# Graph attention over 4096 nodes: one exponential for a whole row of scores, transposes half a step later, value products in two runs of four quads

**Trace summary.** The page is one execution under the profiler, slowest core; times in us unless marked ns, Lnnn a source line. Parts: engine busy times, 40 slices in busy tenths (PEclk is TensorE's granted clock), DMA queues, the critical chain, the costliest instruction groups (busy, mean ns, idle before and its releaser), DMA issues.

```text
span 2121.6 us, 36635 instructions
## 1 busy us (share of the span) xinstructions
PE 2062.3 (97%) x14080; PEld 1463.5 (69%) x14080; DVE 1756.0 (83%) x3583; ACT 1343.5 (63%) x1651; POOL 699.6 (33%) x384
## 2 busy tenths in 40 slices
PE   8999899979999999999899999999999999999997
PEld 3444588858888888887566666666666666666664
DVE  5998889967888888886788888888888888888885
ACT  0000277844444554552588888888888888888886
POOL 1333233220000000003544454544545446454421
PEclk9999999999999999999999999999999999999999
DMA  9888899957776777765522232222322223222200
GB/s 364 314 301 294 290 337 350 366 199 258 279 263 248 274 265 253 264 203 174 191 78 63 88 95 61 85 59 92 95 61 84 59 93 95 61 80 63 94 11 6
DMA packets 104621, 366.64 MB, mean 173 GB/s; under 512 B 9088, under 2 KB 31104, under 8 KB 100352
## 3 DMA queue, kind: packets, MB, share of 16 engines
q1 hardware_dynamic: 103680, 362.20, 49.4%
q0 software_dynamic: 768, 2.10, 0.3%
HBM read 353.78 MB, written 10.49 MB: 172 GB/s over the span
## 4 chain that ended last, share of the span: by engine, by line
PE 81%; DVE 10%; POOL 3%; ACT 2%; issue 2%; DMA 1%; SPq 1%; DVEq 0%; ACTq 0%; POOLq 0%
PE turned L792 21%; PE sums L809 11%; PE pair L773 11%; PE pair L608 10%; PE turned L671 5%; PE turned L680 5%; PE sums L680 5%; DVE low L1236 3%; PE pair L575 3%; PE pair L573 3%; PE pair L574 3%; DVE score L1463 2%; PE sums L818 1%; POOL rstd L1071 1%; POOL var_e L1069 1%
## 5 line engine op out<-in xcount | busy, mean ns | idle before, releaser
L792 PEld LDWEIGHTS turned<-ident,score 128*128 128x128 f32 x4096 | 458.6, 142 | 195.7 <-issue 105.7
L792 PE MATMUL turned<-ident,score 128*128 128x128 f32 x4096 | 588.6, 279 | 1.7 <-ACT probt L1028 1.6
L1019 ACT ACTIVATE score<-score,negmax 128x2048 f32<-128x2048 f32 x256 | 515.0, 2012 | 27.4 <-DVE negmax L1513 27.4
L1028 ACT COPY probt<-turned 128x512 f32<-128x512 f32 x704 | 396.0, 588 | 125.7 <-PE turned L792 122.7
L773 PE MATMUL pair<-keys,qs 128*128 128x512 f32 x1024 | 369.2, 442 | 5.5 <-DVE qmax L1463 3.1
L1471 DVE COPY probt<-turned 128x512 f32<-128x512 f32 x320 | 220.4, 689 | 133.1 <-PE turned L792 132.9
L1069 POOL TENSOR_SCALAR var_e<-mv 128x2 f32<-128x2 f32 (+1 forms) x48 | 40.1, 835 | 879.2 <-DVE mv L1405 460.9
L1463 DVE CUSTOM_DVE_ANT_0 score<-pair,mask 128x1024 f32<-128x1024 f32 x256 | 311.4, 1218 | 10.9 <-PE pair L773 7.8
L1463 DVE CUSTOM_DVE_ANT_0 score<-pair,xb 128x1024 f32<-128x1024 f32 x256 | 311.8, 1218 | 10.2 <-PE pair L773 8.7
L809 PE MATMUL sums<-probt,xa 128*32 128x256 f32 x4096 | 300.2, 388 | 0.0
L1126 POOL TENSOR_SCALAR mask<-rows 128x1024 bf16<-128x1024 f32 x64 | 233.2, 3644 | 99.6 <-DMA rows<-in_adj_rows 95.8
(11 more groups left out here) (139 smaller groups left out, 2737.2 us busy)
## 6 DMA issues: line engine op xcount, KB each, us to landing
raw<-in_adj_cols SPq DMA_DIRECT2D x128, 1024.0 KB, 5.2
rows<-in_adj_rows SPq DMA_DIRECT2D x32, 2048.0 KB, 7.5
cols<-in_adj_cols SPq DMA_DIRECT2D x128, 512.0 KB, 4.7
rows<-in_adj_rows SPq DMA_DIRECT2D x128, 512.0 KB, 4.6
qs<-q_dram SPq DMA_DIRECT2D x128, 64.0 KB
q_dram<-q_out SPq DMA_DIRECT2D x8, 512.0 KB, 4.8
rest_in<-rest_dram SPq DMA_DIRECT2D x16, 256.0 KB, 2.7
xa<-in_x SPq DMA_DIRECT2D x4, 512.0 KB, 10.8
```

What stands on the lines that cost most here:

```text
L792: mm = pe.transpose(turned[slot][:, m * P:(m + 1) * P], score[s % 2][:, t * P:(t + 1) * P], ident[:, :])
L1019: act.activation(score[s % 2][:, m], score[s % 2][:, m], ACT.Exp, bias=negmax3[:, s % 2:s % 2 + 1], accum_out=den3[:, h, half_, i:i + 1]). ...
L1028: act.copy(probt[:, 4 * q:4 * q + 4, i * P:(i + 1) * P], turned[take[s % STEPS, q][1] % 2][:, :].rearrange("p (m n) -> p m n", m=4))\
```

**Timings so far.**

| what | value |
|---|---|
| measured time, median of 3 runs | 2127.29 us (2124.14 to 2127.32) |
| the profiled execution: its own time, its span | 2123.39 us, 2121.6 us |
| busy over the span: PE, DVE, ACT, POOL | 97%, 83%, 63%, 33% |
| busy in 1400 to 1600 us (inside the last stage): PE, DVE, ACT | 199.71, 171.14, 171.32 of 200 us |
| granted TensorE clock there | 1.00 of full speed |
| exponential of 2048 columns (L1019), and the reading of its sum behind it | 2.012 us, 0.194 us |

**Reference program.**

```python
def _layernorm(x, axis=-1, eps=1e-05):
    m = jnp.mean(x, axis=axis, keepdims=True)
    v = jnp.var(x, axis=axis, keepdims=True)
    return (x - m) / jnp.sqrt(v + eps)
...
        def _transformer_conv(x, adj, Wq, bq, Wk, bk, Wv, bv, Ws, bs, Wb):
            n = x.shape[0]
            q = (x @ Wq + bq).reshape(n, H, C)
            k = (x @ Wk + bk).reshape(n, H, C)
            v = (x @ Wv + bv).reshape(n, H, C)
            attn = jnp.einsum('nhc,mhc->hnm', q, k) / np.float32(np.sqrt(C))
            mask = adj == 0.0
            neg = jnp.where(mask[None], -jnp.inf, attn)
            m = jnp.max(neg, axis=-1, keepdims=True)
            all_inf = jnp.isneginf(m)
            e = jnp.where(mask[None], 0.0, jnp.exp(neg - jnp.where(all_inf, 0.0, m)))
            denom = jnp.sum(e, axis=-1, keepdims=True)
            alpha = e / jnp.where(denom == 0.0, 1.0, denom)
            out = jnp.einsum('hnm,mhc->hnc', alpha, v)
            out = jnp.transpose(out, (1, 2, 0)).reshape(n, C * H)
            x_r = x @ Ws + bs
            beta = jax.nn.sigmoid(jnp.concatenate([out, x_r, out - x_r], axis=-1) @ Wb)
            return beta * x_r + (1.0 - beta) * out
...
    x = _layernorm(x + _L0_gnn_ref(L0_gnn_t, x, adj, ...), axis=-1)
    x = _layernorm(x + _L1_gnn_ref(x, adj, L1_gnn_kernel, L1_gnn_bias), axis=-1)
    x = _layernorm(x + _L2_gnn_ref(L2_gnn_t, x, adj, ...), axis=-1)
    x = _layernorm(x + _L3_gnn_ref(x, adj, L3_gnn_Wq, L3_gnn_bq, ...), axis=-1)
```

**Change tried.** The exponential of a tile is one instruction over 4096 columns where there were two over 2048, with one sum where there were two, and ScalarE issues it ahead of the copies of the previous tile's quads 4 to 7. The transposes of quad 0 and up wait for the whole row; quad 3 is transposed at the end of its step instead of at the start of the next. The value products of a head stand in two runs of four quads (quads 0 to 3 in an odd step, 4 to 7 in the even step after it) instead of six runs of one or two quads. On VectorE the copies of quads 5 and 7 stand one quarter later.

```diff
--- before.py
+++ after.py
@@ -226,7 +226,7 @@
         dot_o = sb("dot_o", [P, D], F32, l3)
         qmax3 = sb("qmax3", [P, 2, NQ + 1], F32, l3)
         negmax3 = sb("negmax3", [P, 2], F32, l3)
-        den3 = sb("den3", [P, HEADS, 2, HT], F32, l3)
+        den3 = sb("den3", [P, HEADS, HT], F32, l3)
         dsum = sb("dsum", [P, HEADS, HT], F32, l3)
         dinv = sb("dinv", [P, HEADS, HT], F32, l3)
         dots = sb("dots", [P, 5, HT], F32, l3)
@@ -778,8 +778,8 @@
 
                 sg = STEPS * jj + s
                 for q in quads:
-                    if q % 4 == 0:
-                        pe.wait_ge(exp3, 2 * sg + q // 4 + 1)
+                    if q == 0:
+                        pe.wait_ge(exp3, sg + 1)
                     who, n = order(jj, s, q)
                     if who == "act":
                         slot = take[s % STEPS, q][1] % 2
@@ -836,32 +836,23 @@
                     if tile(jj, HT * (h - lag)):
                         values(jj, h - lag, quads)
 
+                natural = i == 0 and tile(jj, HT * (h - 2))
                 scores(0)
-                turns(2, (3,))
-                if i == 1:
-                    products(1, (0, 1))
                 turns(2, (4,))
                 if i == 0:
-                    products(2, (6,))
-                turns(2, (5,))
+                    products(2, range(4, QUADS))
+                else:
+                    products(1, range(4))
                 scores(1)
-                if i == 0:
-                    products(2, (7,))
-                if i == 1:
-                    products(1, (2,))
-                turns(2, (6,))
+                turns(2, (5, 6))
                 scores(2)
-                if i == 1:
-                    products(1, (3,))
                 turns(2, (7,))
                 turns(1, (0,))
                 scores(3)
                 turns(1, (2,))
-                if i == 0 and tile(jj, HT * (h - 2)):
+                if natural:
                     head_natural(jj, h - 2)
-                turns(1, (1,))
-                if i == 1:
-                    products(1, (4, 5))
+                turns(1, (1, 3))
 
             pe.wait_ge(pp_act, PPA * NC)
             pe.wait_ge(pp_dve, PPD * NC)
@@ -1010,14 +1001,12 @@
             lagged(act, NC, 1, project)
 
 
-            def exps(jj, s, half_):
+            def exps(jj, s):
                 sg = STEPS * jj + s
                 h, i = divmod(s % STEPS, HT)
-                if half_ == 0:
-                    act.wait_ge(max3, sg + 1)
-                m = slice(half_ * N // 2, (half_ + 1) * N // 2)
-                act.activation(score[s % 2][:, m], score[s % 2][:, m], ACT.Exp, bias=negmax3[:, s % 2:s % 2 + 1],
-                               accum_out=den3[:, h, half_, i:i + 1]).then_inc(exp3, 1)
+                act.wait_ge(max3, sg + 1)
+                act.activation(score[s % 2][:, :], score[s % 2][:, :], ACT.Exp, bias=negmax3[:, s % 2:s % 2 + 1],
+                               accum_out=den3[:, h, i:i + 1]).then_inc(exp3, 1)
 
             def out_of_psum(jj, s, quads):
                 for q in quads:
@@ -1032,7 +1021,7 @@
             def step3(jj, s):
                 h, i = divmod(s, HT)
                 if tile(jj, s - 1):
-                    exps(jj, s - 1, 0)
+                    exps(jj, s - 1)
                 if i == 0 and tile(jj, HT * (h - 2)):
                     gg = HEADS * jj + h - 2
                     act.wait_ge(pv_mm, gg + 1)
@@ -1041,7 +1030,6 @@
                 if tile(jj, s - 2):
                     out_of_psum(jj, s - 2, range(4, QUADS))
                 if tile(jj, s - 1):
-                    exps(jj, s - 1, 1)
                     if isinstance(jj, int) and (jj, s) == (0, 1):
                         projections_over(act)
                     out_of_psum(jj, s - 1, range(4))
@@ -1485,19 +1473,18 @@
                 gg, hd = HEADS * jj + h - 2, (h - 2) % HEADS
                 if live:
                     masked(jj, b, s, 0)
-                out(2, 5)
                 if group:
-                    dve.wait_ge(exp3, 2 * HT * (gg + 1))
-                    dve.scalar_tensor_tensor(dsum[:, hd, :], den3[:, hd, 0, :], 1e-30, den3[:, hd, 1, :],
-                                             ALU.max, ALU.add).then_inc(dinv_chain, 1)
+                    dve.wait_ge(exp3, HT * (gg + 1))
+                    dve.tensor_scalar(dsum[:, hd, :], den3[:, hd, :], 1e-30, None, ALU.max).then_inc(dinv_chain, 1)
                 if live:
                     masked(jj, b, s, 1)
                 if group:
                     dve.wait_ge(dinv_chain, 2 * gg + 1)
                     dve.reciprocal(dinv[:, hd, :], dsum[:, hd, :]).then_inc(dinv_chain, 1)
-                out(2, 7)
+                out(2, 5)
                 if live:
                     masked(jj, b, s, 2)
+                out(2, 7)
                 out(1, 2)
                 if group:
                     dve.wait_ge(head_nat, gg + 1)
```

**Forecast.** The prediction took a loop over ScalarE, TensorE and VectorE to bound the last stage: about 17.7 us a head against 16.66, some 65 us over 64 heads, plus 10 us for residual work, so 2202 us, range 2145 to 2245.

**Effect.** Run time went up by 3.6%.

| | before | after |
|---|---|---|
| measured time, median of 4 runs | 2125.72 us (2124.13 to 2127.32) | 2201.03 us (2200.72 to 2202.04) |
| ratio, 95% interval | | 1.0355 [1.0337, 1.0373] |
| profiled execution: its own time, its span | 2123.39 us, 2121.6 us | 2202.04 us, 2200.0 us |

The change makes the kernel 75 us slower. Times are compared between executions at a granted clock of 0.99; one execution, of the kernel with the whole exponential alone, had 0.65 and took 2936.75 us, and its time is left out.

What follows compares the result with a forecast made beforehand.

Steps and rivals of the forecast that it cites:

- a loop over three engines through the whole exponential: Last stage: exponential and ScalarE copies, TensorE's transposes and scores, VectorE's copy and maximum close a loop of 8.3 to 8.9 us.
- a head grow from 16.66 to 17.7 us: Last stage, one odd and one even step together: about 17.7 us against 16.66, some 65 us over 64 heads.
- The whole exponential, 3.9 us, holds quad 0 back in every step: Start of the loop: quad 0 cannot be transposed before the whole exponential has ended, 3.72 + 0.19 = 3.9 us.
- Odd steps take 8.9 us, because quad 6 must be emptied after quad 4: Odd steps: ScalarE must empty quads 4 and 6, 0.59 us each, before quad 0 is transposed; 8.9 us in all.
- Even steps take 8.3 us, and 0.4 to 0.7 us more for VectorE's copy of quad 7: Even steps: 3.9 + 0.6 + 0.9 + 2.9 = 8.3 us, plus 0.4 to 0.7 for quad 7's copy before quad 2.
- VectorE's residual work finds less slack, 10 us more: VectorE in the last stage: residual work, twice a chunk, finds less slack and adds 10 us to the kernel.
- TensorE bounds the stage, and what it saves turns into waits: Last stage: TensorE bounds it before, 24 steps in 200 us, 8.33 each; what the change saves there becomes waits.
- the other outcome that the forecast named: Last stage: shorter handovers, TensorE stays the limit, 1.1 us a head saved, 2057 us; faster by over 0.2%, chance 0.09.

**Why the time was predicted rightly, and where its steps were wrong.**

The kernel took 2201.0 us against 2125.7 before; the forecast was 2202 us, slower. The mechanism that was forecast, a loop over three engines through the whole exponential, is in the trace. But its terms for the two kinds of step were off in opposite directions (8.9 us against 8.54 measured, 8.7 to 9.0 against 9.26 on average), so that the total came within 1 us is in part luck. A step is one tile of 128 rows of one head, a head is an odd and an even step, a quad is one of the eight groups of 4 x 128 columns in which a tile's exponentials are transposed, and residual work is VectorE's work on the residual and layer norm of finished rows. The forecast had a head grow from 16.66 to 17.7 us; where no residual work stood behind it, it grew from 16.52 to 17.55.

**The main cause.** The kernel is slower because the last stage now waits on a loop that closes over ScalarE, TensorE and VectorE. With one exponential for the row, ScalarE cannot empty a transpose buffer for 3.7 us; then come its first copy, the transposes of quads 7 and 0, the last quarter of the next scores, quad 2, its copy on VectorE, the last masked quarter and the maximum, which releases the next exponential. This round sets the odd steps, at 8.54 us in each kernel with the whole exponential and the value runs; the kernel before needed 8.30 us a step on average. With the whole exponential and the two value runs alone it took 2165.6 us, 40 us more than before. The other 35 us come from VectorE's order: copying quads 5 and 7 one quarter later puts both between the second quarter and quad 2, and lengthens the even steps. With VectorE's old order back in the changed kernel it took 2168.1 us, 33 us less, and the even steps fell from 9.01 us (9.46 and 9.56 with the residual's work behind them) to 8.67 to 8.72.

**The whole exponential, 3.9 us, holds quad 0 back in every step.** Half right. With exponentials of 2048 columns in place of 4096 (columns 2048 and up left out) the changed kernel took 2147.0 us, 54 us less: odd steps fell from 8.54 to 7.56 us, even steps did not get shorter. The chain of an even step does not pass its exponential, but goes through TensorE's value run and VectorE's row. When quad 7 was given to ScalarE, the exponential showed on the path of both steps, even steps took 9.13 us each, and the time fell by 5 us only, to 2195.8. Two paths of nearly the same length bind the even step, so shortening one alone gives little.

**Odd steps take 8.9 us, because quad 6 must be emptied after quad 4.** This term was mis-sized. The odd step measured 8.54 us. The copy of quad 6 ran while TensorE transposed quad 7, and added nothing in series.

**Even steps take 8.3 us, and 0.4 to 0.7 us more for VectorE's copy of quad 7.** The sum, 8.7 to 9.0, was borne out by 9.01 us in the trace, but not its parts. With VectorE's old order even steps took 8.67 us, not 8.3, and their chain goes through TensorE's value run and VectorE, not through the exponential. So the late copies cost 0.34 us, and 0.8 to 0.9 in steps with residual work. The sum for the exponential's way through an even step had also left out two pieces of work on the finished head, which stand in the chain where that way binds (quad 7 on ScalarE): ScalarE's copy of its sums (0.26 us) and VectorE's scaling of its result (0.43 us).

**VectorE's residual work finds less slack, 10 us more.** Twice a chunk of four heads it made even steps 9.5 us long instead of 9.01, which is 16 us in 32 steps. In the kernel before it had cost some 7 us already (9.2 us instead of 8.77 in one step a chunk), so 9 us more, as forecast.

**TensorE bounds the stage, and what it saves turns into waits.** Both held. In the kernel before, the chain of waits from 1433 to 1450 us is TensorE's work alone, and PE was busy for 199.7 of 200 us, yet the value runs alone, which take 10.6 us of PE's busy time out of 200, moved nothing: 2124.0 us, ratio 0.9995 [0.9986, 1.0005]. The 10.0 us came back as waits for ScalarE's copies, behind the second half of an exponential. So the other outcome that the forecast named, 2057 us with TensorE still the limit and the saving kept, had no ground even without the whole exponential. The Trainium skill says on this, in Perfetto Trace Analysis, section Identifying the Most-Contended Engine, that TensorE's busy share is no good measure of how close a kernel is to its roofline. The traces agree: the same work in the same time showed PE busy for 199.7 us of 200 in one kernel and for 190.0 in the other.

**What one knob at a time would have told.** The parts do not add up. Alone, the whole exponential costs 100 us (2225.4) and the value runs 0; together they cost 40. Putting the two half exponentials back into the changed kernel did not help, but gave 2222.1 us; its chain has the second half between ScalarE's copies, with TensorE waiting behind it. The later transposes and VectorE copies thus cost 98 us with half exponentials (2222.1 against 2124.0) and 35 with the whole one (2201.0 against 2165.6). With the whole exponential nearly all of that is VectorE's order; with halves it is open which move costs it. It is also open why the exponential alone costs as much as 100 us, as the one trace of that kernel was taken at a granted clock of 0.65; that short value runs between the transposes lengthen the loop there is an inference from the 60 us that the longer runs take off.

**What to carry to other kernels.**

Where each engine works through its list in order and hands to the next, look for the round trip that leads from an instruction back to its own next one, and add it up with the handovers; if it is near the step time, a longer instruction on an engine that is not the busiest slows the kernel, as ScalarE's did, which had been busy for 171 of 200 us. Before work is taken off the busiest engine, check by one run of that alone what waits come in its place. Merging two instructions into one saves their overhead but also delays everything that stood between them; here that was the copies which let TensorE go on. Where two paths of nearly equal length bind a step, time the parts of a change one by one and together, as their costs do not add up.

**What the runs showed of the hardware.**

One exponential of 4096 columns took 3.718 us where one of 2048 took 2.012, so 0.833 us for each 1000 columns and 0.31 us on top. One exponential of 4096 columns had been seen at 3.715 us in stage three of the kernel before too. The Trainium skill gives about 280 ns + 0.833 ns a column for such an instruction with a pointer for its bias (ScalarE: Activation LUTs, section What ACT_TABLE_LOAD costs), which by its figures would be an estimate of 3.69 us; the trace agrees within 1%. The saving did not help the kernel: 39 us less of ScalarE's exponentials (515.0 to 475.9) went with 75 us more of time.
